# Routing of an expert layer: the token of each slot from a product of two tables, rows gathered by the experts, instead of scatters into a dispatch buffer

## The chip, the cores and the metric

The kernel runs on one core of a Trainium2 chip (trn2). The metric is the device time of one launch in microseconds. A profile is one execution taken by the hardware profiler. PE is TensorE (PEld its weight loads), DVE is VectorE, ACT is ScalarE, POOL is GpSimd, SP is the engine whose queue issues most DMAs; a line number such as L1040 is that of the kernel before.

## The reference

A decoder of two layers on 32 sequences of 128 tokens of width 256 (4096 tokens). The change touches the third of six steps, a mixture of 8 experts with two choices for each token and a capacity of 1024 slots for each expert (8192 slots):

```python
x = _layernorm(x + _L0_attn_ref(...))          # a gated linear recurrence
x = _layernorm(x + _L0_xattn_ref(x, ctx, ctx, ...))
x = _layernorm(x + _L0_ffn_ref(x, wg, w1, b1, w2, b2))   # the experts
x = _layernorm(x + _L1_attn_ref(...))
x = _layernorm(x + _L1_xattn_ref(x, ctx, mask, ...))     # needs keys and values of ctx
x = _layernorm(x + _L1_ffn_ref(...))

def _L0_ffn_ref(x, wg, w1, b1, w2, b2):
    ...
    scores = jax.nn.softmax(xt @ wg, axis=-1)
    topv, topi = jax.lax.top_k(scores, K)                # K = 2
    topv = topv / jnp.sum(topv, axis=-1, keepdims=True)
    flat = jax.nn.one_hot(topi.T, E, dtype=jnp.int32).reshape(K * N, E)
    locs = jnp.cumsum(flat, axis=0) - 1                  # place in the expert's queue
    pos = jnp.sum(locs * flat, axis=-1).reshape(K, N).T
    valid = pos < capacity                               # later tokens are dropped
    gate = topv * valid.astype(topv.dtype)
    disp = jnp.zeros((E, capacity, M)).at[topi, pos_c].add(xk)
    h = jax.nn.relu(jnp.einsum('ecm,emh->ech', disp, w1) + b1[:, None, :])
    y = jnp.einsum('ech,ehm->ecm', h, w2) + b2[:, None, :]
    out = jnp.sum(gate[..., None] * y[topi, pos_c], axis=1)
```

A slot that no token takes may hold any row: its result is never read, since the combination reads y only at slots of tokens, with gate 0 for dropped ones.

## The kernel before

The tokens are processed in 16 units of two sequences. Every engine runs its own program, in the order of the lists to which the parts are added (`add("tensor", ...)`), and waits on semaphores. There is no scheduler.

*First stage* (`a_sync` to `a_gpsimd`): both attentions of the first layer, as a software pipeline of 22 steps over 16 units with a lag of six. SP loads x and ctx and stores the turned context (`cF_d`) and the result (`x2_d`). The last matmul of a unit gives its eight routing logits a token (L656), and ScalarE reads them (L726). In steps 2 to 5 ScalarE also issues 32 DMAs (L749) that fill the dispatch buffer `disp_d` with zeros. A step of ScalarE begins with a square and a root (L688, L690), on which GpSimd's product (L846) and VectorE's scan (L801) follow.

*Routing* (`r_vector`): VectorE picks the two best experts of each token (L918 to L930), TensorE counts with two matmuls over the one-hots how many tokens stand ahead (`r_tensor`, L970 and L971), and VectorE turns that into the slot of each choice: `slot` and, with dropped tokens moved out of range, `slot2` (L957, L958; `slot_s` is its integer form). SP reads `x2_d` back in four loads (L1014), with the first experts' weights between them (L1090, L1091), and GpSimd issues 64 indirect DMAs (L1040), one for a choice and 128 tokens, that scatter rows of x2 to their slots in `disp_d`.

*Keys and values* (`kv_tensor`, `kv_scalar`, beside the routing): keys and values of the second cross attention for 16 units, each 16 matmuls on TensorE (L485, L493), two copies on ScalarE (L997, L998), and a store (L1027). ScalarE's copies of a unit wait for the store of the unit two before. TensorE's queue holds ranks first, then all 16 units; SP loads and stores for them after the loads of x2.

*Experts* (`m_sync` to `m_vector`): 16 tiles of 512 slots, two for each expert. SP waits for all scatters, then loads tiles from `disp_d` (L1101). TensorE turns a tile (L1141) and multiplies it with weights that VectorE has split into a high and a low part, eight pieces for each expert (`split_piece`, L1189 to L1193; the first eight stand in VectorE's queue right behind the routing). The rows of y are stored, and the next stage gathers them by slot (L1317).

## Time and profile before

| | us |
|---|---|
| runs | 1808.55, 1820.18, 1821.3 |
| median | 1820.18 |
| the profiled execution: its own time | 1811.28 |
| the profiled execution: span of the trace | 1809.5 |
| busy in it: PE, DVE, ACT, POOL | 1530.5, 1142.9, 771.9, 561.3 |

Times in rows of the trace count from the start of its span. "Idle before", and the name behind an arrow in a timeline, say how long the engine stood idle just before the instruction and what ended that; "issue" means that nothing the profile shows was waited for, "remote" that it names no engine of the core as the releaser.

### The profile page before, as it was taken

The page shows a single profiled execution, that of the slowest core. Times are in us where ns is not written, and L with a number is a line of the kernel's source. Part 1 is how long each engine was busy: PE and PEld are TensorE (multiplying, and loading weights), DVE is VectorE, ACT ScalarE, POOL GpSimd, SP SyncE. Part 2 cuts the span into 40 slices and gives each one's busy share as a digit, 9 for nine tenths or more (in the row PEclk, how much of TensorE's full clock was granted, in tenths as well). Part 3 has the DMA queues.
Part 4 walks back from the last instruction along what each step waited for, and adds up shares of the span by engine and source line. Part 5 has one row for each costly group of instructions (what it writes and reads, how often), then busy time and mean ns, then how long its engine had stood idle before and what let it go on. Part 6 is the DMA issues. An engine that isn't in the chain of part 4 may idle for free.

```text
span 1809.5 us, 34185 instructions
## 1 busy us (share of the span) xinstructions
PE 1530.5 (85%) x12614; PEld 1354.7 (75%) x12614; DVE 1142.9 (63%) x2367; ACT 771.9 (43%) x1463; POOL 561.3 (31%) x648
## 2 busy tenths in 40 slices
PE   3679884328999999995777776999999999999997
PEld 2567773217888899995666655888887999998997
DVE  2579996100555555543788863787786777767765
ACT  4567741002544444442344442544543444444442
POOL 1356652750000000003556521111110444444444
PEclk8789996759999999997999996999999999999999
DMA  6432216435022222302122224112212445554552
GB/s 217 139 107 70 87 47 207 168 115 199 12 93 94 94 93 93 105 28 89 53 70 71 73 72 140 56 59 72 71 46 61 102 103 106 121 109 90 108 108 66
DMA packets 136045, 172.56 MB, mean 95 GB/s; under 512 B 11186, under 2 KB 116892, under 8 KB 135396
## 3 DMA queue, kind: packets, MB, share of 16 engines
q1 hardware_dynamic: 125156, 145.89, 28.4%
q0 software_dynamic: 6144, 16.41, 2.9%
q10 hardware_dynamic: 4608, 8.39, 1.3%
q8 instruction: 92, 1.51, 0.4%
q14 instruction: 45, 0.37, 0.1%
HBM read 115.45 MB, written 55.57 MB: 95 GB/s over the span
## 4 chain that ended last, share of the span: by engine, by line
PE 39%; DVE 6%; issue 4%; DMA 2%; ACT 1%; POOL 1%; SPq 0%; DVEq 0%; POOLq 0%; ACTq 0%
PE psum L518 16%; PE psum L1699 3%; PE psum L1683 3%; PE psum L1341 2%; PE psum L1677 2%; PE psum L1660 2%; PE psum L485 2%; PE psum L493 2%; PE psum L477 1%; DVE arena_y L463 1%; DMA arena_x<-wT_d 1%; DVE arena_y L1465 1%; PE psum L1367 1%; PE psum L2060 1%; PE psum L1399 1%
## 5 line engine op out<-in xcount | busy, mean ns | idle before, releaser
L2040 POOL TENSOR_TENSOR d_g_parts<-arena_w,d_g_parts 128x512 fp32r<-128x512 f32 x128 | 165.7, 1295 | 240.2 <-ACT d_g_parts L2172 229.0
L518 PE MATMUL psum<-d_v_high,d_g_parts 128*128 128x256 f32 x1024 | 201.9, 281 | 1.8 <-DVE arena_x L1832 1.6
L518 PE MATMUL psum<-d_x_parts,d_v_high 128*128 128x256 f32 x1024 | 192.6, 287 | 5.2 <-issue 3.5
L518 PE MATMUL psum<-m_w_high,m_h_parts 128*128 128x256 f32 x1024 | 188.1, 284 | 0.0
L1167 ACT ACTIVATE arena_x<-psum,b_e 128x512 f32<-128x512 f32 x128 | 88.2, 689 | 195.1 <-PE psum L518 96.4
L518 PEld LDWEIGHTS psum<-d_v_high,d_g_parts 128*128 128x128 f32 x1024 | 166.0, 189 | 2.5 <-issue 1.8
L518 PEld LDWEIGHTS psum<-d_x_parts,d_v_high 128*128 128x128 f32 x1024 | 157.7, 190 | 10.9 <-issue 5.1
L518 PE MATMUL psum<-m_xF_parts,m_w_high 128*128 128x512 f32 x512 | 160.0, 394 | 2.1 <-DVE m_xF_parts L513 2.1
L518 PEld LDWEIGHTS psum<-m_w_high,m_h_parts 128*128 128x128 f32 x1024 | 160.8, 192 | 0.0
L2180 ACT ACTIVATE arena_y<-psum 128x512 f32<-128x512 f32 x128 | 76.6, 598 | 166.3 <-PE psum L518 166.1
L518 PE MATMUL psum<-m_w_low,m_h_parts 128*128 128x256 f32 x512 | 144.9, 283 | 0.0
L518 PE MATMUL psum<-d_vu_low,d_g_parts 128*128 128x256 f32 x512 | 144.2, 282 | 0.0
L518 PE MATMUL psum<-d_x_parts,d_vd_low 128*128 128x256 f32 x512 | 144.0, 281 | 0.0
L2269 DVE SCALAR_TENSOR_TENSOR psum<-arena_y,psum 128x512 f32<-128x512 f32 x128 | 88.5, 691 | 85.4 <-ACT arena_y L2180 85.2
L1310 POOL COPY c_idx_t<-slot_g 128x4 int32<-128x4 int32 (+1 forms) x16 | 2.9, 182 | 446.9 <-POOLq L362 446.8
L518 PEld LDWEIGHTS psum<-m_xF_parts,m_w_high 128*128 128x128 f32 x512 | 96.3, 191 | 21.9 <-issue 2.5
L513 DVE TENSOR_TENSOR m_h_parts<-arena_x,m_h_parts 128x512 fp32r<-128x512 f32 x128 | 84.6, 687 | 44.2 <-ACT m_h_parts L1171 44.2
L1771 ACT ACTIVATE arena_x<-psum,arena_x 128x1024 f32<-128x1024 f32 x64 | 71.2, 1112 | 92.8 <-PE psum L1683 92.8
L485 PE MATMUL psum<-arena_x,arena_w 128*128 128x256 f32 x128 | 35.6, 428 | 79.8 <-ACT arena_x L998 58.2
L513 DVE TENSOR_TENSOR m_xF_parts<-psum,m_xF_parts 128x512 fp32r<-128x512 f32 x32 | 20.5, 682 | 129.2 <-ACT m_xF_parts L1178 129.2
L2275 DVE TENSOR_TENSOR arena_w<-psum,arena_x 128x512 f32<-128x512 f32 x128 | 88.5, 691 | 21.1 <-DMA arena_x<-wT_d 16.6
L518 PE MATMUL psum<-m_xF_parts,m_w_low 128*128 128x512 f32 x256 | 100.6, 393 | 0.0
(262 smaller groups left out, 3824.8 us busy)
## 6 DMA issues: line engine op xcount, KB each, us to landing
arena_x<-wT_d SPq DMA_DIRECT2D x128, 256.0 KB
arena_y<-in_L_ffn_w SPq DMA_DIRECT2D x16, 1024.0 KB, 8.0
disp_d<-arena_w ACTq DMA_DIRECT2D x32, 256.0 KB
x_d<-arena_x SPq DMA_DIRECT2D x32, 256.0 KB, 2.3
kv_d<-arena_x SPq DMA_DIRECT2D x16, 512.0 KB
arena_x<-disp_d SPq DMA_DIRECT2D x16, 512.0 KB, 8.5
y_d<-arena_x SPq DMA_DIRECT2D x16, 512.0 KB, 8.9
arena_x<-kv_d SPq DMA_DIRECT2D x16, 512.0 KB, 3.2
```

What stands on the lines that cost most here:

```text
L485: ins = nc.tensor.matmul(dst[:, m * T:(m + 1) * T], w[name][:, c, m * P:(m + 1) * P], src[:, c, :], start=(c == 0), stop=(c == NC_ - 1))
L493: ins = nc.tensor.matmul(dst[:, b * D:(b + 1) * D], src[:, c, b * S:(b + 1) * S], w[name][:, c, :], start=(c == 0), stop=(c == NC_ - 1))
L513: return nc.vector.tensor_tensor(dst, src, high.bitcast(F32), ALU.subtract)
L518: ins = nc.tensor.matmul(dst, left[a_], right[b_], start=start and k == 0, stop=stop and k == 2, skip_group_check=True)
L1167: nc.scalar.activation(M["hr"][:, m % 4, :], bank(2 + m % 4), ACT.Relu, bias=b1_e[:, (u.c // 2) % 2, m:m + 1]).then_inc(m_hs, 1)
L1683: ins = nc.tensor.matmul(bank(4 + quad % 2)[:, j * S:(j + 1) * S], X["k"][rows, u.p, par, c * T + b * S:c * T + (b + 1) * S], X["q"][rows, ...
L1699: ins = nc.tensor.matmul(bank(7)[32 * quad:32 * quad + 32, (kind * NC_ + c) * S:(kind * NC_ + c + 1) * S], left, X["eT"][:, b, at:at + S], ...
L1771: nc.scalar.activation(X["eT"][:, b, half * 1024:(half + 1) * 1024].rearrange("p (q n) -> p q n", q=2), psum[:, 4:6, :], ACT.Exp, scale=HD ...
L2040: nc.gpsimd.tensor_tensor(K["gP"][:, s % 4, 1], K["g"][:, s % 2], K["gP"][:, s % 4, 0].bitcast(F32), ALU.subtract).then_inc(d_gl, 1)
L2180: nc.scalar.activation(K["th"][:, s % 2], bank(2 + s % 4).rearrange("p (k t) -> p k t", k=2), ACT.Tanh, scale=0.5).then_inc(d_th, 1)
L2269: nc.vector.scalar_tensor_tensor(z, K["th"][:, s % 2].rearrange("p k t -> p (k t)"), 1.0, z, ALU.add, ALU.mult).then_inc(d_t, 1)
L2275: nc.vector.tensor_tensor(K["g"][:, s % 2], z, K["w"][:, s // 4, 2 * (s % 4):2 * (s % 4) + 2, :] .rearrange("p k t -> p (k t)"), ALU.mult) ...
```

## The change

The dispatch buffer is gone: its zero fills, the loads of x2, the scatters, the wait of the tiles for them. In its place each slot gets the number of its token. A slot is 128 times a block plus a lane. VectorE makes, for each of the 64 pairs of choice and sequence, a one-hot of the lane of each token's slot (four instructions); GpSimd makes a table of 65 block limits, with the token's number where the limit is not above its slot (64 instructions); TensorE sums the products of the two over all 64 pairs (64 matmuls in four parts, placed between projections 6 to 10 of the keys and values). The difference of neighbouring columns is the token of each slot. GpSimd then gathers four times 128 rows of x2 for each tile.

Other work moves with that. The first experts' weights are loaded by SP in step 16 of the first stage; four of the turned contexts in step 17; TensorE projects unit 0 of the keys and values in step 20 of it, ahead of the last turn of x2; unit 1 comes ahead of the ranks. Their buffers are four deep instead of two. The last stores of keys and values are waited for ahead of the first expert matmul and no longer ahead of the first turn.

```diff
 # a_sync
+                if t.fixed and t.n == UNITS:
+                    m_weights(sp, Unit(0, 0))
+                    m_weights(sp, Unit(0, 2))
+                if t.fixed and t.n == UNITS + 1:
+                    for k in range(2):
+                        landed(sp, a_cst, Unit(0, 2 + k))
+                    for k in range(4):
+                        kv_load(sp, Unit(0, k, 4))
 # a_tensor
+                if t.fixed and t.n == UNITS + A_LAG - 2:
...
+                    kv_project(pe, Unit(0, 0, 4))
 # a_scalar
-                if t.fixed and 2 <= t.n < 6:
...
-                        act.dma_start(disp_d[k * n:(k + 1) * n, :].rearrange("(p r) d -> p (r d)", p=P),
-                                      zeros[:, :]).then_inc(s_prefill, 16)
 # r_vector
-            nc.vector.tensor_copy(slot_s[:, :, :], R["slot2"]).then_inc(r_slots, 1)
+            then(nc.vector.tensor_scalar(R["lane_i"], slot_g[:, :, :], P - 1, None, ALU.bitwise_and))
+            then(nc.vector.tensor_copy(R["lane"], R["lane_i"]))
+            n = KB // R_PARTS
+            for part in range(R_PARTS):
+                at = slice(part * n, (part + 1) * n)
+                nc.vector.tensor_tensor(R["lane_oh"][:, at, :], flat["lane"][:, at, None].broadcast_to([P, n, P]),
+                                        table("lane")[:, None, :].broadcast_to([P, n, P]),
+                                        ALU.is_equal).then_inc(r_oh, 1)
+            dve.wait_ge(r_sums, 1)
+            then(nc.vector.tensor_copy(R["sums"], bank(6)[:, 0:NB + 1]))
+            nc.vector.tensor_tensor(slot_row[:, :], R["sums"][:, 0:NB], R["sums"][:, 1:NB + 1],
+                                    ALU.subtract).then_inc(r_rows, 1)
+        def r_gpsimd(pool):
+            pool.wait_ge(r_v, RV_SLOT)
+            slot2 = R["slot2"].rearrange("p c b -> p (c b)")
+            n = KB // R_PARTS
+            for part in range(R_PARTS):
+                for j in range(part * n, (part + 1) * n):
+                    ins = nc.gpsimd.tensor_scalar(R["block_id"][:, j, :], table("block"), slot2[:, j:j + 1],
+                                                  table("token")[:, j % B:j % B + 1], ALU.is_le, ALU.mult)
+                ins.then_inc(r_id, 1)
+        def r_slot_rows(pe, part):
+            pe.wait_ge(r_oh, part + 1)
+            pe.wait_ge(r_id, part + 1)
+            n = KB // R_PARTS
+            for k in range(part * n, (part + 1) * n):
+                ins = nc.tensor.matmul(bank(6)[:, 0:NB + 1], R["lane_oh"][:, k, :], R["block_id"][:, k, :],
+                                       start=(k == 0), stop=(k == KB - 1))
+            if part == R_PARTS - 1:
+                ins.then_inc(r_sums, 1)
 # kv_tensor
+            for n in range(1, UNITS):
+                kv_project(pe, Unit(0, n, 4))
+                if n == 1:
+                    r_ranks(pe)
+                if 6 <= n < 6 + R_PARTS:
+                    r_slot_rows(pe, n - 6)
 # kv_scalar
-                landed(act, kv_st, u.back(2))
+                landed4(act, kv_st, u.back(4))
 # r_sync: the four loads of x2 and the weights between them
-                sp.dma_start(R["x"][:, at].rearrange("p u b d -> p (u b) d"),
...
 # the scatters (r_gpsimd)
-                        nc.gpsimd.indirect_dma_start(
-                            out=disp_d,
...
 # experts
+        def m_gpsimd(pool):
+            for k in range(2):
+                pool.wait_ge(a_st[k], 16 * per_parity)
+            pool.wait_ge(r_rows, 1)
+            for n in range(TILES):
+                u = Unit(0, n)
+                done(pool, m_T, u.back(2))
+                for q in range(MS):
+                    at = n * MS + q
+                    nc.gpsimd.indirect_dma_start(
+                        out=M["x"][:, u.p, q, :], out_offset=None, in_=x2_d.rearrange("b s d -> (b s) d"),
+                        in_offset=bass.IndirectOffsetOnAxis(ap=slot_row[:, at:at + 1], axis=0),
+                        ).then_inc(m_in[u.p], 16)
 # m_sync: the loads of tiles
-                    sp.dma_start(M["x"][:, u.p], disp_t[u.n]).then_inc(m_in[u.p], 16)
 # m_tensor
-            for k in range(2):
-                pe.wait_ge(kv_st[k], 16 * per_parity)
...
+                if t.fixed and t.n == 1:
+                    for k in range(4):
+                        pe.wait_ge(kv_st[k], 16 * (UNITS // 4))
```

TensorE, from the last turn but one of the first stage on, before (L477 turns, L656 logits, L970 and L971 ranks, L485 and L493 one projection):

```order
L477 MATMUL psum<-arena_w,arena_x 128x128 x4
L656 MATMUL psum<-w_route,arena_x 128x8 x4
L477 MATMUL psum<-arena_w,arena_x 128x128 x4
L656 MATMUL psum<-w_route,arena_x 128x8 x4
L970 MATMUL psum<-arena_x,arena_w 128x512
L971 MATMUL psum<-arena_x,arena_w 128x512
L485 MATMUL psum<-arena_x,arena_w 128x256 x4
L493 MATMUL psum<-arena_w,arena_x 128x256 x4
```

The same place of TensorE's queue now (L664 logits, L1000 and L1001 ranks):

```order
L477 MATMUL psum<-arena_w,arena_x 128x128 x4
L664 MATMUL psum<-w_route,arena_x 128x8 x4
L485 MATMUL psum<-arena_y,arena_w 128x256 x4
L493 MATMUL psum<-arena_w,arena_y 128x256 x4
L477 MATMUL psum<-arena_w,arena_x 128x128 x4
L664 MATMUL psum<-w_route,arena_x 128x8 x4
L485 MATMUL psum<-arena_y,arena_w 128x256 x4
L493 MATMUL psum<-arena_w,arena_y 128x256 x4
L1000 MATMUL psum<-arena_x,arena_w 128x512
L1001 MATMUL psum<-arena_x,arena_w 128x512
L485 MATMUL psum<-arena_y,arena_w 128x256 x4
L493 MATMUL psum<-arena_w,arena_y 128x256 x4
```

One projection has moved ahead of the last turn and the last logits, and one ahead of the ranks. Five projections (2 to 6) stand between the ranks and the first part of the slot sums, and then parts and projections take turns:

```order
L493 MATMUL psum<-arena_w,arena_y 128x256 x4
L1009 MATMUL psum<-arena_x 128x65 x16
L485 MATMUL psum<-arena_y,arena_w 128x256 x4
L493 MATMUL psum<-arena_w,arena_y 128x256 x4
L1009 MATMUL psum<-arena_x 128x65 x16
```

L1009 is a part of the slot sums, which TensorE had no counterpart of. VectorE at the end of the routing, before (L957 and L958 make slot2, L959 the integers for the scatters, L1189 and the next row begin the weight splits):

```order
L957 TENSOR_SCALAR arena_x<-arena_x 128x64
L958 TENSOR_TENSOR arena_x<-arena_x 128x64
L959 CAST slot_s<-arena_x 128x64
L1189 CAST m_piece<-arena_y 128x512
L513 TENSOR_TENSOR m_w_low<-arena_y,m_piece 128x512
```

And now (L975 are the one-hots, L979 and L980 the copy of the sums and their difference, L1211 the first weight split):

```order
L966 TENSOR_SCALAR arena_x<-arena_x 128x64
L967 TENSOR_TENSOR arena_x<-arena_x 128x64
L969 TENSOR_SCALAR arena_x<-slot_g 128x64
L970 CAST arena_x<-arena_x 128x64
L975 TENSOR_TENSOR arena_x<-arena_x,arena_w 128x2048 x4
L979 COPY arena_x<-psum 128x65
L980 TENSOR_TENSOR slot_row<-arena_x 128x64
L1211 CAST m_piece<-arena_y 128x512
```

The weight splits now stand behind the copy of the sums, which waits for the last part on TensorE.

## Rows read from the trace of the kernel before

**Rows 1.** Timeline, 292 to 455 us: start, duration, engine, line, output and input.

```profile
292.12 0.42 DVE L918 TENSOR_REDUCE arena_x<-logits 128x32 f32<-128x256 f32 x1 [3.75 <-ACT logits L726]
...
309.18 0.23 DVE L958 TENSOR_TENSOR arena_x<-arena_x 128x64 f32<-128x64 f32 x1
...
309.55 0.42 DVE L1189 CAST m_piece<-arena_y 128x512 fp32r<-128x512 f32 x1
...
310.65 1.22 POOL L1040 DMA_INDIRECT disp_d<-arena_x,slot_s  x1 [23.15 <-issue]
...
322.98 0.43 DVE L1193 CAST m_w_high<-m_piece 128x512 fp32r<-128x512 f32 x1
...
392.00 0.98 POOL L1040 DMA_INDIRECT disp_d<-arena_x,slot_s  x1 [0.30 <-issue]
...
449.96 1.94 PE L1141 MATMUL psum<-arena_w,arena_x 128*128 128x128 f32 x8 [6.59 <-DMA arena_x<-disp_d]
...
454.00 1.19 PE L518 MATMUL psum<-m_xF_parts,m_w_high 128*128 128x512 f32 x2 [2.10 <-DVE m_xF_parts L513]
```

**Rows 2.** Windows: us, busy (instructions) of each engine, granted clock, DMA share, GB/s.

```profile
292.00:310.00 18.00, 3.78 (x4) 1.17 (x4) 13.97 (x33) 1.60 (x3) 0.00 (x0) 0.50 0.97 321
...
340.00:376.00 36.00, 0.00 (x0) 0.00 (x0) 0.00 (x0) 0.00 (x0) 27.47 (x29) 0.55 0.29 103
```

**Rows 3.** Waits, 290 to 460 us: us in total, times, longest us.

```profile
ACT arena_x L997 <- remote: 72.6, 3, 41.7
...
PE psum L1141 <- DMA arena_x<-disp_d: 6.6, 1, 6.6
```

**Rows 4.** Timeline of TensorE: one unit's logits, and two successive projections' first halves.

```profile
279.29 1.06 PE L656 MATMUL psum<-w_route,arena_x 128*128 128x8 f32 x8 [0.69 <-ACT arena_x L719]
...
429.37 1.89 PE L485 MATMUL psum<-arena_x,arena_w 128*128 128x256 f32 x8
...
432.83 1.89 PE L485 MATMUL psum<-arena_x,arena_w 128*128 128x256 f32 x8
```

**Rows 5.** Waits of ScalarE, 20 to 110 us.

```profile
ACT arena_x L688 <- issue: 22.8, 4, 6.4
```

**Rows 6.** Timeline of GpSimd: its first product of four steps of the first stage.

```profile
77.57 1.26 POOL L846 TENSOR_TENSOR arena_x<-arena_x 128x512 f32<-128x512 f32 x1 [6.25 <-ACT arena_x L690]
98.13 1.26 POOL L846 TENSOR_TENSOR arena_x<-arena_x 128x512 f32<-128x512 f32 x1 [6.91 <-ACT arena_x L690]
...
128.37 1.27 POOL L846 TENSOR_TENSOR arena_x<-arena_x 128x512 f32<-128x512 f32 x1 [0.38 <-ACT arena_x L690]
142.04 1.27 POOL L846 TENSOR_TENSOR arena_x<-arena_x 128x512 f32<-128x512 f32 x1 [0.42 <-ACT arena_x L690]
```

**Rows 7.** Groups by line and form, GpSimd: busy us, mean ns, idle before.

```profile
L855 POOL TENSOR_TENSOR arena_x<-arena_x 128x512 f32<-128x512 f32 x16 | 20.3, 1270 | 26.9 <-DVE arena_x L801 26.9
...
L861 POOL TENSOR_TENSOR arena_x<-arena_x 128x256 f32<-128x256 f32 x16 | 11.7, 732 | 6.3 <-DVE arena_x L764 6.3
...
L471 POOL TENSOR_TENSOR X_st<-X_st,minus_half 128x2 f32<-128x2 f32 x16 | 11.2, 701 | 197.9 <-DVE X_st L451 197.8
```

**Rows 8.** Groups by line and form, VectorE: 2048 and 512 elements.

```profile
L1854 DVE TENSOR_REDUCE arena_x<-psum 128x16 f32<-128x2048 f32 x32 | 73.3, 2290 | 39.5 <-PE psum L1660 39.5
...
L947 DVE TENSOR_TENSOR arena_x<-arena_x 128x512 f32<-128x512 f32 x1 | 0.7, 692 | 0.0
```

**Rows 9.** Timeline, 114 to 117 us: VectorE and GpSimd at once.

```profile
114.58 1.35 POOL L846 TENSOR_TENSOR arena_x<-arena_x 128x512 f32<-128x512 f32 x1 [0.29 <-ACT arena_x L690]
...
114.90 1.57 DVE L787 TENSOR_TENSOR arena_x<-arena_x 128x508 f32<-128x508 f32 x1
```

**Rows 10.** Timeline of the later stage: the last of four gathers and the first use.

```profile
850.09 0.95 POOL L1317 DMA_INDIRECT arena_y<-y_d,c_idx_t  x1 [0.30 <-issue]
...
853.33 1.80 DVE L1465 SCALAR_TENSOR_TENSOR arena_y<-arena_y,gates 128x256 f32<-128x256 f32 x4 [0.75 <-DMA arena_y<-y_d,c_idx_t]
```

**Rows 11.** Waits of TensorE in the experts, 454 to 840 us.

```profile
PE psum L1141 <- DMA arena_x<-disp_d: 3.9, 6, 0.9
```

More of the change, by code:

```diff
@@ L91, in constants @@
         "base": row(np.arange(E0) * CAP),
+        "lane": row(np.arange(P)),
+        "block": row(P * np.arange(SLOTS // P + 1)),
+        "token": np.arange(P)[:, None] + S * np.arange(B)[None, :],
     }
@@ L676, in step @@
                     to_feature(bank(2), A["x"][:, u0.p]).then_inc(aT_x, 1)
+                if t.fixed and t.n == UNITS + A_LAG - 2:
+                    for read in (a_tha, a_thx, a_xF, a_cF):
+                        pe.wait_ge(read, UNITS)
+                    pe.wait_ge(s_late, 16 * N_LATE)
+                    kv_project(pe, Unit(0, 0, 4))
             pipelined(pe, UNITS, A_LAG, step)
@@ L883, in decoder @@
         arena_x.reset()
+        R["lane_oh"] = arena_x.take([P, KB, P])
+        R["block_id"] = arena_x.take([P, KB, NB + 1])
+        KV = {"kv": arena_x.take([P, 4, 2, NC_ * T])}
         for n in ("eq", "rk", "l2"):
@@ L892, in decoder @@
             R[n] = arena_x.take([P, B])
-        for n in ("posk", "basek", "valid", "slot", "slot2"):
+        for n in ("posk", "basek", "valid", "slot", "slot2", "lane"):
             R[n] = arena_x.take([P, TOP0, B])
-        R["x"] = arena_x.take([P, UNITS, UB, D])
+        R["lane_i"] = arena_x.take([P, KB]).bitcast(I32).rearrange("p (c b) -> p c b", c=TOP0)
+        R["sums"] = arena_x.take([P, NB + 1])
+        arena_y.reset(10240)
+        KV["cF"] = arena_y.take([P, 4, NC_, T])
         r_v = sem("r_v")
-        r_ex, r_rank, r_slots = sem("r_ex"), sem("r_rank"), sem("r_slots")
-        r_in, r_sc = ([sem(f"{n}_{k}") for k in range(4)] for n in ("r_in", "r_sc"))
-        R_CHUNK = UNITS // 4
-        RV_ONEHOT, RV_GAP = 11, 12
+        r_ex, r_rank, r_oh, r_id, r_sums, r_rows = sem("r_ex"), sem("r_rank"), sem("r_oh"), sem("r_id"), sem("r_sums"), sem("r_rows")
+        R_PARTS = 4
+        RV_ONEHOT, RV_GAP, RV_SLOT = 11, 12, 30
         per_parity = UNITS // 2
@@ new lines, in decoder, with kv_load, kv_project @@
+        kv_in, kv_st = ([sem(f"{n}_{k}") for k in range(4)] for n in ("kv_in", "kv_st"))
+        kv_p, kv_s = sem("kv_p"), sem("kv_s")
+        def kv_load(sp, u):
+            done(sp, kv_p, u.back(4))
+            sp.dma_start(KV["cF"][:, u.c % 4].rearrange("p c t -> p (c t)"), cF_d[u.n]).then_inc(kv_in[u.c % 4], 16)
+        def kv_project(pe, u):
+            landed4(pe, kv_in, u)
+            done(pe, kv_s, u.back(2), 2)
+            project_features(bank(2 + 2 * u.p), "L1_xattn_Wk", KV["cF"][:, u.c % 4])
+            project_rows(bank(3 + 2 * u.p), "L1_xattn_Wv", KV["cF"][:, u.c % 4]).then_inc(kv_p, 1)
@@ L980, in kv_tensor @@
         def kv_tensor(pe):
-            for s, per in ((a_dec, 1), (a_thx, 1), (a_xF, 1), (a_cF, 1), (a_vs, 1), (a_qr, 1), (a_qp, 2), (a_kt, 2), (a_r2, 1),
-                           (a_sc, 1), (a_lg, 1)):
+            for s, per in ((a_dec, 1), (a_vs, 1), (a_qr, 1), (a_qp, 2), (a_kt, 2), (a_r2, 1), (a_sc, 1),
+                           (a_x1F, 1), (a_x2F, 1), (a_lg, 1)):
                 pe.wait_ge(s, UNITS * per)
-            pe.wait_ge(s_late, 16 * N_LATE)
-            def step(u):
-                landed4(pe, kv_in, u)
-                done(pe, kv_s, u.back(2), 2)
-                project_features(bank(4 + u.p), "L1_xattn_Wk", KV["cF"][:, u.c % 4])
-                project_rows(bank(6 + u.p), "L1_xattn_Wv", KV["cF"][:, u.c % 4]).then_inc(kv_p, 1)
@@ L1017, in r_sync @@
[L1017 removed]
             def step(t):
                 u0, u2 = t.at(0, UNITS), t.at(2, UNITS)
[L1021 to L1024 removed]
+                if u0 and u0.n >= 4:
+                    kv_load(sp, u0)
                 if u2:
                     done(sp, kv_s, u2, 2)
[L1027 removed]
@@ L1046, in decoder @@
+            for n in range(UNITS + 2):
+                step(Unit(0, n, 4))
         add("vector", r_vector)
+        add("gpsimd", r_gpsimd)
         add("scalar", r_scalar)
         add("scalar", kv_scalar)
-        add("tensor", r_tensor)
         add("tensor", kv_tensor)
         add("sync", r_sync)
-        add("gpsimd", r_gpsimd)
         MT = 512
@@ L1091, in m_weights @@
             sp.dma_start(M["w"][:, buf, 1].rearrange("p (c d) -> p c d", c=HC), w2_e[v.div(2)]).then_inc(m_w[buf], 16)
+        def m_gpsimd(pool):
[11 more added lines that the diff above has]
+                        ).then_inc(m_in[u.p], 16)
         def m_sync(sp):
-            for k in range(4):
-                sp.wait_ge(r_sc[k], 16 * 4 * (UNITS // 4))
             def step(t):
-                u = t.at(0, TILES)
-                if u and not (u.fixed and u.n >= TILES):
-                    done(sp, m_T, u.back(2))
-                    sp.dma_start(M["x"][:, u.p], disp_t[u.n]).then_inc(m_in[u.p], 16)
                 v = t.back(-2)
@@ L1233, in decoder @@
         add("sync", m_sync)
+        add("gpsimd", m_gpsimd)
         add("tensor", m_tensor)
```

70 lines of the change are left out of this document (14 added, 56 removed).

## The prediction

> **What bounds the kernel now.** I read the timeline across the two ends of the routing stretch first, then the windows inside it, then its waits, and only then the prices of single instructions. The change rebuilds what lies between the last logits and the first expert matmul, so I measure that as one length: VectorE begins on the logits at 292.12 us and the first expert matmul starts at 454.00 [rows 1], 161.9 us. TensorE does little in it: not one matmul from 340 to 376 us [rows 2]. What runs through the hole is GpSimd: 64 scatters, the first at 310.65 and the last at 392.00 [rows 1], one each 1.29 us. They are waited for twice. Directly: a tile of an expert is loaded only when all scatters have landed, and TensorE waits 6.6 us for the first tile at the end [rows 3]. Indirectly: the sixteen key/value projections, which have nothing to do with routing, stand still meanwhile. ScalarE's copy of a projection waits until the store of the projection two before it has reported, and three such waits, put down as "remote", hold 72.6 us, the longest 41.7 [rows 3]; TensorE waits for ScalarE. Where nothing holds them, the projections come one each 3.46 us (429.37 to 432.83 [rows 4]). So the stretch is not work but a queue of waits, and 16 x 3.46 = 55 us of projections are the floor under it.
>
> The second place is the ramp of the first stage. ScalarE issues the 32 zero fills itself, in four groups, and after each it starts its next square late: 22.8 us in four waits that end in "issue" [rows 5]. The steps around them are long: GpSimd's first product of a step starts at 77.57 and again at 98.13, 20.6 us apart, against 13.7 in the settled loop (128.37 to 142.04) [rows 6].
>
> **The change, part by part.** From here on times are counted from VectorE's start on the logits (0 is 292.12 us of the trace before).
>
> *Zero fills gone.* The four stalls stand in the chain from square to product, scan, layernorm, TensorE and back to ScalarE, so a step shrinks by the stall in it: that of 20.6 us, with the longest stall of 6.4, to 14.2, still not under the 13.7 of the settled loop, which is what would be late next; the earlier steps carry fewer units and have more room. I count all 22.8 us. If something else is late there the gain goes to nothing. The 4 MB of weights and four context tiles are now issued by SP in the last steps of this stage, and behind them in SP's queue stand the context loads of the last two units. At the 321 GB/s of the window from 292 to 310 [rows 2], in which the same weights are loaded now, 4.2 MB are 13 us. SP issues a context tile a step or more (13.7 us) before TensorE turns it; that cover makes the cost nothing, and without it 13 us. The projection of unit 0 now stands ahead of the last turn of x2 on TensorE: +3.5, no cover counted. The stage: -19.3.
>
> *Tables.* VectorE's chain to slot2 is the same, and ends at 17.3 (row at 309.18 [rows 1]). GpSimd then builds its table in 64 instructions of 65 elements. No row shows this instruction. A sum takes 732 ns at 256 elements and 1270 at 512 [rows 7]: 2.10 ns an element over 0.19 us, so 0.33 us at 65. Below it lies the fixed part alone, 0.19; above it the power of two elements, 0.70, and at the far end the 512-element sum, 1.27. I take 0.33, since a compare and a product are nearer to a sum than to a power: 21.2 us. VectorE's four one-hots are 128x2048; the row of that length is a reduction, 2.29 us [rows 8]: 9.2 us. The two don't run freely side by side: VectorE's maximum at 114.90, with two inputs in SBUF, takes 1.57 us under a GpSimd product [rows 9], where such an instruction takes 0.69 alone [rows 8], and ends as if it had begun when the product ended. So I add the one-hots to the table: GpSimd is done at 17.3 + 21.2 + 9.2 = 47.7, its four parts at 31.8, 37.1, 42.4 and 47.7. If nothing collides, 9 us earlier; nothing makes it dearer than the sum.
>
> *TensorE.* Projection 1 and the ranks end at 8.9 as the ranks do before; projections 2 to 6 take 17.3, to 26.2; then TensorE waits for part 0 until 31.8. All that is queued behind it, projections 7 to 15 included, is late by these 5.6 us. A part is 16 products; the logits' four products with 8 columns take 1.06 us [rows 4], 0.265 each, so a part takes 4.2. With a projection between them the parts end at 36.0, 43.7, 51.4 and 59.1; parts 1 to 3 of the table are there when asked for, the last with 7.2 us to spare. VectorE's copy and difference, 0.5, give the rows of all slots at 59.6. Projections 10 to 15 take 20.8, to 79.9, ScalarE's last two copies 1.1, and turning, copying and splitting the first tile 4.0, as from 449.96 to 454.00 [rows 1]: 85.0. TensorE now waits for the last stores just ahead of the first expert matmul; I add 1, at most 5. So 86 against 161.9: -75.9.
>
> *What this hides.* VectorE waits for the sums ahead of its eight weight splits, which took 13.9 us (309.55 to 323.4 [rows 1]): done at 73.5, 6.4 ahead of the last projection. GpSimd's first tile is four gathers. In the later stage four gathers of y are issued 1.3 us apart, and the data of the one issued at 850.09 are used at 853.33 [rows 10]: the first tile is there at about 68, 13 ahead. Without projections 10 to 15 beside them both would be on the path.
>
> *Experts.* The tiles came from SP, behind its other waits, and TensorE waited 3.9 us for six of them [rows 11]. Now GpSimd waits only for the buffer, a tile ahead. A tile takes it 5.1 us, and the 16 tiles have up to (850 - 454)/16 = 24.8 us each [rows 1, 10]. -3.9; bounds 0 and -3.9. Later stages are unchanged.
>
> Sum: -19.3 - 75.9 - 3.9 = -99.1 on the profiled execution's own 1811.3 (span 1809.5 and 1.8 around it), 1712.2. The median of the runs shown is 1820.2, 8.9 above that execution; the lowest is 1808.6. I put 1715, between the two levels.
>
> **Rivals**, from the forecast of 1715.
>
> 1. *The table is dear.* At 0.70 us an instruction GpSimd ends at 71.3 instead of 47.7; the last part ends at 75.5, 16.4 later: 1731. For it: a power costs 0.70 for two elements [rows 7], so the price depends on the operation. Against it: the sums lie on one line. The Trainium skill (GPSIMD Engine Reference, section 3.1, Elementwise) says that data-dependent branching costs some 12 cycles an element. If the compare branched, that would be an estimated 0.65 us on top of 0.19 at the 1.2 GHz of its section 1, and the time 1740; no row of this trace has a compare on GpSimd.
>
> 2. *The table decides and the kernel is slower.* One mechanism, in the same place: TensorE's queue stops at the first part, and all projections behind it. After the 7.2 us of slack the 99 us are used up at 0.33 + 106.3/64 = 2.0 us an instruction; at 2.3 the time is 118.9 above the forecast, 1834. Only a price per element like that of the power speaks for it; no plain sum of up to 512 elements reaches 1.3 us [rows 7].
>
> 3. *The gathers hold the projections as the scatters did.* The first eight, from 59.6 to some 73, run beside projections 10 to 13. For it speak the "remote" waits [rows 3]. Against it: four buffers for the stores instead of two, and eight transfers instead of 64. At worst all 13 us: 1728. The Trainium skill (DMA: Bandwidth & Descriptors, Queues, rings and completion order) says that a completion increment lands only after every earlier write of its DMA engine, across its queues. By that rule stores and loads of the projections would report late beside gathers too; that rows 3 show reports 41.7 us late agrees with it, though not with how long.
>
> 4. *The ramp gains nothing.* For it: a step without zero fills, from 98.13 to 114.58 [rows 6, 9], still took 16.5 us, with no stall in it. Against it: the stalls sit in ScalarE's own order of work. 1715 + 22.8 = 1738.
>
> **How the numbers follow.** Forecast 0.70; rival 1 0.12; rival 2 0.02; rival 3 0.08; rival 4 0.08. Low end: table and one-hots don't collide (-5.6), and some of the stretch's start is faster, at the profiled execution's level: 1698. High end: rival 1 or 4 at the level of the median, 1735 to 1743, with part of another: 1752. What a measurement of this kernel can tell from no change is about 1%; only rival 2, or mishaps for which no row speaks, lead there: faster 0.96, same 0.02, slower 0.02.
>
> **What would show it.** The logits done some 19 us earlier, near 273; the first expert matmul 86 us behind them; 64 table instructions near 0.33 us, and table or one-hots stretched while both run; TensorE waiting once for a part of the table, some 6 us; no "remote" waits at the key/value copies; no waits for tiles in the experts. I am wrong if TensorE waits at every part (rivals 1 and 2), if key/value copies wait for stores behind the sums (rival 3), or if steps of the ramp stay near 20 us (rival 4).

## The result, and the profile after

Over ten executions each, the changed kernel takes 1711.98 us (1707.20 to 1720.44) against 1817.83 us (1808.55 to 1822.86): ratio 0.943, 95% interval 0.9407 to 0.9453. The profiled execution took 1709.68 us, its span is 1707.9, 101.6 under the span before. The forecast was 1715 us, faster.

The two ends of the routing stretch, from the timeline of the changed kernel (start, duration, instruction, and the idle time ahead with what ended it), to be laid beside [rows 1]:

```profile
265.83 0.42 DVE L927 TENSOR_REDUCE arena_x<-logits 128x32 f32<-128x256 f32 x1 [4.52 <-ACT logits L739]
...
281.46 44.68 POOL L989 TENSOR_SCALAR arena_x<-arena_w,arena_x 128x65 f32<-128x65 f32 x64 [21.02 <-DVE arena_x L967]
...
281.94 8.94 DVE L975 TENSOR_TENSOR arena_x<-arena_x,arena_w 128x2048 f32<-128x2048 f32 x4
...
298.91 7.06 PE L1009 MATMUL psum<-arena_x 128*128 128x65 f32 x32 [8.71 <-POOL arena_x L989]
...
310.74 3.68 PE L1009 MATMUL psum<-arena_x 128*128 128x65 f32 x32
...
317.76 3.68 PE L1009 MATMUL psum<-arena_x 128*128 128x65 f32 x32
...
326.29 3.76 PE L1009 MATMUL psum<-arena_x 128*128 128x65 f32 x32 [1.33 <-POOL arena_x L989]
...
330.08 0.23 DVE L979 COPY arena_x<-psum 128x65 f32<-128x65 f32 x1 [39.20 <-PE psum L1009]
...
352.45 1.09 PE L1163 MATMUL psum<-arena_w,arena_x 128*128 128x128 f32 x8 [1.18 <-ACT arena_x L1043]
355.64 0.70 PE L518 MATMUL psum<-m_xF_parts,m_w_high 128*128 128x512 f32 x2 [2.10 <-DVE m_xF_parts L513]
```

The logits come at 265.83 instead of 292.12, and the first expert matmul 89.8 us behind them instead of 161.9. What follows it takes 1352.3 us (355.64 to 1707.9) instead of 1355.5. So:

| term | forecast | measured |
|---|---|---|
| up to the logits | -19.3 | -26.3 |
| logits to first expert matmul | -75.9 | -72.1 |
| the rest | -3.9 | -3.2 |
| sum | -99.1 | -101.6 |

Two terms missed by 7.0 and 3.8 us, in opposite directions; that the sum is only 2.5 us off is in part luck. First the second term: the table took 44.7 us where 30.4 was forecast (21.2 of its own, 9.2 of the one-hots), and TensorE waited 8.7 us for the first part instead of 5.6. It also worked slowly behind the wait: part 0 takes 7.06 us, parts 1 and 2 take 3.68. The windows of TensorE say why (busy time, granted clock, DMA share, GB/s):

```profile
290.00:296.00 6.00, 0.20 (x1) 0.92 0.52 175
296.00:302.00 6.00, 3.09 (x15) 0.50 0.00 0
302.00:308.00 6.00, 6.00 (x25) 0.50 0.00 1
308.00:314.00 6.00, 6.00 (x42) 0.94 0.21 77
```

After the pause the granted clock is 0.50, the 1.2 of its two levels of 1.2 and 2.4 GHz, until about 308. In the first stage the ramp is gone, as GpSimd's first products of each step show, beside [rows 6]:

```profile
74.82 1.67 POOL L850 TENSOR_TENSOR arena_x<-arena_x 128x512 f32<-128x512 f32 x1
88.85 1.27 POOL L850 TENSOR_TENSOR arena_x<-arena_x 128x512 f32<-128x512 f32 x1 [0.39 <-ACT arena_x L703]
102.56 1.27 POOL L850 TENSOR_TENSOR arena_x<-arena_x 128x512 f32<-128x512 f32 x1 [0.37 <-ACT arena_x L703]
116.21 1.27 POOL L850 TENSOR_TENSOR arena_x<-arena_x 128x512 f32<-128x512 f32 x1 [0.42 <-ACT arena_x L703]
```

The product that stood at 142.04 is at 116.21; no step is over 14.1 us.

### The profile page after: what moved, and what is told of

It is laid out like the page before. It is cut to its first block, busy times and chain, and to the rows that moved or that the text cites. A ratio compares the mean times of both kernels' runs of the same rounds, so it can differ in the third digit from the quotient of the medians.

```text
span 1707.9 us, 34289 instructions
## 1 busy us (share of the span) xinstructions
PE 1528.6 (90%) x12742; PEld 1360.6 (80%) x12742; DVE 1160.4 (68%) x2374; ACT 771.6 (45%) x1463; POOL 611.1 (36%) x711
## 4 chain that ended last, share of the span: by engine, by line
PE 45%; DVE 5%; issue 4%; ACT 1%; POOL 1%; DMA 0%; DVEq 0%; SPq 0%; POOLq 0%; ACTq 0%
PE psum L518 20%; PE psum L1722 4%; PE psum L1706 3%; PE psum L1364 3%; PE psum L1700 2%; PE psum L1683 2%; PE psum L485 2%; PE psum L493 2%; PE psum L477 2%; DVE arena_y L463 1%; DVE arena_y L1488 1%; PE psum L2083 1%; PE psum L1390 1%; PE psum L1677 1%; DVE C_st L437 1%
## 5 line engine op out<-in xcount | busy, mean ns | idle before, releaser
L1189 ACT ACTIVATE arena_x<-psum,b_e 128x512 f32<-128x512 f32 x128 | 88.2, 689 | 188.9 <-PE psum L518 86.7
L1117 POOL DMA_INDIRECT arena_x<-x_d,slot_row x64 | 66.2, 1034 | 262.5 <-PE psum L1163 242.1
L2195 ACT ACTIVATE d_g_parts<-arena_w 128x512 fp32r<-128x512 f32 x128 | 80.3, 627 | 51.5 <-DVE arena_w L2298 51.5
L518 PEld LDWEIGHTS psum<-m_w_low,m_h_parts 128*128 128x128 f32 x512 | 98.2, 192 | 0.0
```

What stands on the lines that cost most here:

```text
L518: ins = nc.tensor.matmul(dst, left[a_], right[b_], start=start and k == 0, stop=stop and k == 2, skip_group_check=True)
L1117: nc.gpsimd.indirect_dma_start(out=M["x"][:, u.p, q, :], out_offset=None, in_=x2_d.rearrange("b s d -> (b s) d"), in_offset=bass.IndirectO ...
L1189: nc.scalar.activation(M["hr"][:, m % 4, :], bank(2 + m % 4), ACT.Relu, bias=b1_e[:, (u.c // 2) % 2, m:m + 1]).then_inc(m_hs, 1)
L2195: nc.scalar.activation(K["gP"][:, s % 4, 0], K["g"][:, s % 2], ACT.Copy).then_inc(d_gh, 1)
```

## The experiments

Ratios are against the kernel before, run on the same chip; the changed kernel's own is 0.943.

**The table: price or collision?** The one-hots first, GpSimd's table behind them.

```diff
             pool.wait_ge(r_v, RV_SLOT)
+            pool.wait_ge(r_oh, R_PARTS)
```

> The changed kernel with GpSimd's table held back until VectorE's four one-hots are done. Two readings of the 6.85 us that the second instruction of GpSimd's table took. Collision (VectorE's back-to-back two-input instructions keep GpSimd off): every one of the 64 instructions takes 0.57 to 0.59 us, the table runs from +25.1 to +61.6 us and ends within 1.5 us of the changed kernel's +60.4; total within 2 us of it. First use (a price paid once when such an instruction starts): one instruction still takes 6 to 7 us, the table ends at +67 to +68, total 6 to 8 us above the changed kernel.

And a look at single forms: 20 instructions at the start.

```diff
+            for k in range(4):
+                nc.gpsimd.tensor_scalar(form[:, 0, k, 0:NB + 1], table("block"), table("block")[:, k:k + 1],
+                                        table("token")[:, k:k + 1], ALU.is_le, ALU.mult)
...
```

> The changed kernel with 20 more GpSimd instructions at its start, where VectorE is idle: four each of the table's form (65 columns, two operands from columns), the same with 33 and with 128 columns, with 65 columns and two constants, and a sum of two tables of 65 columns. The prediction took 0.33 us for 65 columns from the line through 256 and 512 columns of two-input sums. If the form with operands from columns is dear in itself, the constants' form and the sum take 0.3 to 0.35 us and the table's 0.57; if the fixed price of any instruction is higher than that line says, all of 65 columns take 0.5 to 0.6 us and 33 columns hardly less (0.5); if it is a price by column, 33 columns take 0.3 and 128 take 1.1 us. The first use, with nothing on VectorE, shows whether an instruction of 6 to 7 us comes without a collision. The total is longer by the 12 to 20 us that stand ahead of the first stage, or not at all where that start waits for loads.

The table of the first run is one row of its timeline:

```profile
291.58 36.57 POOL L990 TENSOR_SCALAR arena_x<-arena_w,arena_x 128x65 f32<-128x65 f32 x64 [30.50 <-DVE arena_x L975]
```

36.57 us for 64 is 0.571 each; in the changed kernel the row of its line reads:

```profile
L989 POOL TENSOR_SCALAR arena_x<-arena_w,arena_x x64: 586/590/6852, 281.5 to 325.6; 128x65 f32<-128x65 f32 x64
```

(minimum, median, maximum in ns). One instruction of 6.85 us (from 282.09) ran into the one-hots, and the next took 2.43 us; without the collision the 64 are 8.1 us shorter together, nearly all of the 8.94 that the one-hots take. The table ends at +61.7, as this reading expected. The total was 1715.8 us, 0.9447 (0.9414 to 0.9480): the wait for the first part grew to 10.1 us. That is 3.8 us over the changed kernel's median, where within 2 were expected, but the intervals overlap. Collision, then. The second run settles the first use as well: with VectorE idle (18.4 to 25.3 us) the first four of the same form show no such instruction. These are its five forms (minimum, median, maximum in ns, and the first and last start), and what VectorE did beside the last two:

```profile
L387 POOL TENSOR_SCALAR form<-arena_w x4: 581/582/613, 18.6 to 20.3; 128x65 f32<-128x65 f32 x4
L390 POOL TENSOR_SCALAR form<-arena_w x4: 474/476/477, 20.9 to 22.3; 128x33 f32<-128x33 f32 x4
L393 POOL TENSOR_SCALAR form_w<-arena_w x4: 781/791/963, 22.8 to 25.1; 128x128 f32<-128x128 f32 x4
L396 POOL TENSOR_SCALAR form<-arena_w x4: 448/642/1145, 26.0 to 27.7; 128x65 f32<-128x65 f32 x4
L398 POOL TENSOR_TENSOR form<-arena_w x4: 312/312/702, 28.8 to 30.0; 128x65 f32<-128x65 f32 x4
```

```profile
26.68 0.71 DVE L798 SCALAR_TENSOR_TENSOR arena_x<-arena_x 128x512 f32<-128x512 f32 x1
27.31 1.25 DVE L802 TENSOR_TENSOR_SCAN arena_x<-arena_x,arena_w 128x512 f32<-128x512 f32 x1
28.60 0.69 DVE L807 TENSOR_TENSOR arena_x<-arena_x 128x508 f32<-128x508 f32 x1
```

By the medians the table's form (L387, L390, L393) costs (791 - 476)/95 = 3.3 ns a column over 0.37 us. The constants (L396) and the sum (L398) ran beside two-input instructions of VectorE, so their longest read as collisions again and their shortest as the price: 0.31 us for the sum, three times of four, and 0.45 for the constants, once. So the first reading comes nearest: the sum lies on the line of [rows 7] (0.31 against 0.33), and the form with operands from columns is dear in itself (0.58). The constants, at 0.45, are cheaper than columns but dearer than that reading had them. The total of this one execution, 1714.7, is 2.7 us over the changed kernel's median; 12 to 20 us were not added.

**What the wait costs.** First, both tables on VectorE.

```diff
+                then(nc.vector.tensor_tensor(R["block_id"][:, at, :], table("block")[:, None, :].broadcast_to(wide),
+                                             flat["slot2"][:, at, None].broadcast_to(wide), ALU.is_le))
+                nc.vector.tensor_tensor(R["block_id"][:, at, :], R["block_id"][:, at, :],
+                                        table("token")[:, tok, None].broadcast_to(wide), ALU.mult).then_inc(r_id, 1)
...
-        add("gpsimd", r_gpsimd)
```

> The changed kernel with the block table built by VectorE too: for each part of 16 columns one comparison and one product of 128 x 16 x 65 elements, then the one-hots of the part. At 1.12 ns an element (the one-hots of 128 x 2048 took 2.28 us) a part costs 1.16 + 1.16 + 2.28 = 4.6 us, so the parts are ready at +20.9, +25.6, +30.3 and +35 us after the logits, before TensorE gets to them (+24.3, +32, +40, +47). Theory (what the change left on the table is GpSimd's price of 0.57 us an instruction, beside one-hots that hold it off): TensorE waits for no part, the 8.7 and 1.3 us go and the slow stretch behind the first wait with them; first expert matmul at about +77 instead of +89.8 us, total about 12.5 us below the changed kernel, 1699 us or 0.936 of before. Rival (TensorE is bound by something else there, the projections' loads or copies, and would have lost the time anyway): within 3 us of the changed kernel, 0.943.

1702.0 us, 0.938 (0.9353 to 0.9407). TensorE's rows of its timeline (the logits are at 266.70):

```profile
291.13 3.68 PE L1005 MATMUL psum<-arena_x 128*128 128x65 f32 x32
...
298.16 3.68 PE L1005 MATMUL psum<-arena_x 128*128 128x65 f32 x32
...
305.19 3.68 PE L1005 MATMUL psum<-arena_x 128*128 128x65 f32 x32
...
312.21 3.68 PE L1005 MATMUL psum<-arena_x 128*128 128x65 f32 x32
...
338.35 1.09 PE L1158 MATMUL psum<-arena_w,arena_x 128*128 128x128 f32 x8 [1.18 <-ACT arena_x L1039]
341.55 1.19 PE L518 MATMUL psum<-m_xF_parts,m_w_high 128*128 128x512 f32 x2 [2.10 <-DVE m_xF_parts L513]
```

No part is waited for, and the first expert matmul comes at +74.9 instead of +89.8. Of these 15 us about 10 arrive at the end, where 12.5 were expected: the logits are 0.9 later, and the rest takes 1356.0 instead of 1352.3, part of it the slower TensorE that the third experiment looks at. Second, only the parts' place in TensorE's order.

```diff
-                if 6 <= n < 6 + R_PARTS:
-                    r_slot_rows(pe, n - 6)
+                if 9 <= n < 9 + R_PARTS:
+                    r_slot_rows(pe, n - 9)
```

> The changed kernel with only TensorE's order altered: the four parts of the routing product stand behind projections 9 to 12 instead of 6 to 9. If the cost was the wait of 8.7 us and the slow TensorE behind it, TensorE now gets to part 0 at +34.7 us (ready at +33.1), to part 1 at +42.4 (42.2), to part 2 at +50 (51.4) and to part 3 at +59 (60.4), so that 2 to 3 us of waits are left; the sums come at about +65 as before, the weight splits end at +79, and the first expert matmul at +80 to +81 instead of +89.8: 8 to 10 us below the changed kernel, 0.938 of before. If the ranks and sums decide by themselves (the splits and gathers behind them are what the experts wait for) it stays within 2 us of the changed kernel.

1705.4 us, 0.9408 (0.9377 to 0.9439). The waits fell to 2.4 us, and with the logits at 265.46 the first expert matmul came at +81.1, as expected:

```profile
346.56 1.19 PE L518 MATMUL psum<-m_xF_parts,m_w_high 128*128 128x512 f32 x2 [3.00 <-DVE m_xF_parts L513]
```

Of these 8.7 us the profiled executions keep 5.3, as what follows took 3.8 longer; the interval overlaps that of the changed kernel, and 8 to 10 were expected. Third, on top of both tables on VectorE, the experts' first tile turned ahead of the last projection; the wait for the last stores moves from TensorE to ScalarE with it.

```diff
+                if n == UNITS - 2:
+                    m_turn(pe, Unit(0, 0, 4))
...
-            pe.wait_ge(kv_s, 2 * UNITS)
```

> The version with both tables on VectorE, and besides the turn of the experts' first tile (eight transposes of 1.09 us, two copies of ScalarE, two splits of VectorE) set ahead of the last projection instead of behind it; the first experts' matmuls then wait only for the copies of the bank they write. In that version TensorE stood still 1.18 + 2.10 us ahead of the first expert matmul and then ran at a granted clock of 0.73 and 0.70 in 338 to 350 us. If those gaps are the cost, the first expert matmul comes at about +71 us after the logits instead of +74.9, with no wait over 0.6 us, the clock stays at 1.00 up to 350 us, which gives back 3 to 4 us more: 5 to 7 us below that version, 1696 us, 0.934 of before. Rival (the weight splits of VectorE or the gathers are as late as the turn): 0 to 2 us, 0.937.

1694.0 us, 0.9327 (0.9299 to 0.9355), the best of all. The first expert matmul comes at +71.7 without a wait, and 8 us are gained where 5 to 7 were expected. The window 340 to 350, first of the version with both tables on VectorE, then of this one:

```profile
340.00:350.00 10.00, 8.45 (x25) 0.66 0.22 69
```

```profile
340.00:350.00 10.00, 9.47 (x42) 1.00 0.22 77
```

In the first of the two, pauses of 1.18 and 2.10 us had gone ahead of the clock of 0.66; without them it stays at 1.00. In the changed kernel the same two pauses were followed by 0.81 in 354 to 358 and 0.76 in 358 to 362.

**The first stage.** The fills back, and the fills of the kernel before issued by SyncE.

```diff
+                if t.fixed and 2 <= t.n < 6:
...
+                    for k in range((t.n - 2) * part, (t.n - 1) * part):
+                        act.dma_start(disp_d[k * n:(k + 1) * n, :].rearrange("(p r) d -> p (r d)", p=P),
+                                      zeros[:, :]).then_inc(s_prefill, 16)
```

> The changed kernel with the 32 zero fills put back on ScalarE's queue in steps 2 to 5 of the first stage; they write a buffer that nothing reads. Theory (the fills' issue stops ScalarE, which the first stage waits for, and slows TensorE's clock with it): the logits come 20 to 26 us later, at 286 to 292 us instead of 266, and the total is 20 to 26 us longer, 1732 to 1738 us or 0.956 of before. Rival (the ramp gains nothing without them; the 26 us came from the loads and waits that the change moved out of the first stage): logits at 266 to 270, total within 4 us of the changed kernel, 0.943 to 0.945.

> The kernel before with its 32 fills issued by SyncE in steps 2 to 5 instead of by ScalarE, all else as it was. Two readings of what the fills cost: the issue (a full queue stops the engine that issues, and ScalarE is the one that the stage waits for), then with SyncE as issuer the steps fall to 9 to 14 us, the logits come 15 to 26 us sooner than at 292, and the total is 1790 to 1803 us, 0.988 of before; or the writing itself (8.4 MB beside the loads of x and ctx), then the loads queue behind the fills on SyncE as well, steps stay at 13 to 20 us and the total is within 6 us of before, 0.997 to 1.003.

With the fills back: 1744.1 us, 0.9597 (0.9558 to 0.9637), and the four waits of [rows 5] again:

```profile
ACT arena_x L705 <- issue: 23.3, 4, 6.5
```

Its logits are at 295.10, 29.3 later than without; expected were 20 to 26. With SyncE as issuer: 1791.4 us, 0.9877 (0.9836 to 0.9918), logits at 264.05 instead of 292.12, no such wait at ScalarE, though the same bytes are written. The first rows on the logits, with the fills back and with SyncE as issuer:

```profile
295.10 0.42 DVE L940 TENSOR_REDUCE arena_x<-logits 128x32 f32<-128x256 f32 x1 [4.52 <-ACT logits L743]
```

```profile
264.05 0.42 DVE L917 TENSOR_REDUCE arena_x<-logits 128x32 f32<-128x256 f32 x1 [2.97 <-ACT logits L734]
```

The issue on ScalarE was the cost, not the writing. Both ways it comes to 28 to 29 us at the logits, more than its own 22.8, and to 32 and 25 us in the medians. Leaving the fills out of the kernel before was not tried, since it would read rows that nothing has written.

Unit 0's projection taken out of the first stage again:

```diff
-                if t.fixed and t.n == UNITS + A_LAG - 2:
...
-                    kv_project(pe, Unit(0, 0, 4))
...
-            for n in range(1, UNITS):
+            for n in range(UNITS):
```

> The changed kernel with unit 0's projection taken out of the first stage and put first in the routing stage, as in the kernel before. The prediction counted 3.5 us for it ahead of the logits. If it pays those, the logits come 3.5 us sooner here and the first expert matmul at the same time: total unchanged, 0.943. If it stood in time in which TensorE was idle anyway, the logits stay within 1 us of 265.8 and what follows is later by 0 to 3.5 us, as TensorE's wait of 8.7 us for the first part shrinks by 3.46 us and takes it up: total within 2 us. If it also kept TensorE's clock up, the stage's last step runs here at a granted clock under 1.00, the last matmul of the logits takes up to 1.88 us instead of 1.06, and the logits are later by 1 to 3 us: total 1 to 4 us longer, 0.944 to 0.945.

1719.2 us, 0.9468 (0.9434 to 0.9502). TensorE's timeline:

```profile
263.10 1.87 PE L664 MATMUL psum<-w_route,arena_x 128*128 128x8 f32 x8 [0.69 <-ACT arena_x L727]
266.00 3.75 PE L485 MATMUL psum<-arena_y,arena_w 128*128 128x256 f32 x8 [1.03 <-ACT logits L734]
...
275.33 1.02 PE L995 MATMUL psum<-arena_x,arena_w 128*128 128x512 f32 x2
...
303.20 7.06 PE L1004 MATMUL psum<-arena_x 128*128 128x65 f32 x32 [8.72 <-POOL arena_x L984]
```

The logits are only 0.6 us sooner (265.23): the projection stood in idle time and kept the clock up (the last logits take 1.87 at the lower clock, 1.06 in the changed kernel). What I expected behind it was wrong: the wait for part 0 did not shrink. The ranks stand behind two projections now, the first of them at the lower clock, and come 4.3 us later (276.19 against 271.85 for the second product); the table waits for the ranks, so all moved together, and the first expert matmul comes at +94.4 instead of +89.8. The medians differ by 7 us, though the intervals overlap.

**What held the projections before.** The prediction said: a copy waits for the store of two units before. Four kernels on that.

```diff
-... "kv": arena_x.take([P, 2, 2, NC_ * T])}
+... "kv": arena_x.take([P, 4, 2, NC_ * T])}
...
-                landed(act, kv_st, u.back(2))
+                landed4(act, kv_st, u.back(4))
```

> The kernel before with four buffers instead of two between ScalarE's copies of the projections and their stores. In it unit 2 waited 41.7 us and unit 3 another 23.5 us for the stores of units 0 and 1 while the scatters ran (310.65 to 392.00 us). Theory (a store's receipt comes back only with the scatters that are queued, however many buffers there are): units 2 and 3 now go ahead, unit 4 waits to about 376 and unit 5 to about 401 us, the last unit's copy comes two pitches (6.9 us) sooner than 443.4, the total is 5 to 8 us shorter, 0.996 of before. Rival (the two buffers were the whole hold; stores that are in flight together come back together within some us): no wait over 10 us, the last copy at about 385 to 390 us, the first expert then waits for the scattered rows, at about 406 instead of 454 us, and the total is 40 to 48 us shorter, 0.975.

Total 1818.6, 1.0005 (0.998 to 1.003): both readings fell. ScalarE's copies of units 0 to 4 in it:

```profile
327.51 0.60 ACT L997 ACTIVATE arena_x<-psum 128x512 f32<-128x512 f32 x1 [27.67 <-issue]
337.23 0.60 ACT L997 ACTIVATE arena_x<-psum 128x512 f32<-128x512 f32 x1 [8.63 <-remote]
378.59 0.60 ACT L997 ACTIVATE arena_x<-psum 128x512 f32<-128x512 f32 x1 [40.28 <-issue]
403.12 0.60 ACT L997 ACTIVATE arena_x<-psum 128x512 f32<-128x512 f32 x1 [23.44 <-remote]
404.09 0.60 ACT L997 ACTIVATE arena_x<-psum 128x512 f32<-128x512 f32 x1
```

The projections that the second, third and fourth of them wait for, from TensorE's timeline of the same run:

```profile
329.04 1.90 PE L493 MATMUL psum<-arena_w,arena_x 128*128 128x256 f32 x8
...
332.50 1.90 PE L493 MATMUL psum<-arena_w,arena_x 128*128 128x256 f32 x8
...
341.25 2.59 PE L493 MATMUL psum<-arena_w,arena_x 128*128 128x256 f32 x8
```

With four buffers the first four copies wait for no store at all, and are held as long as before, 6 to 59 us behind the ends of these rows. Next, ScalarE's loop written out, and the copies moved to VectorE:

> The kernel before with ScalarE's sixteen pairs of projection copies written out one after the other instead of in a loop of four; order, waits and work are the same. With four buffers ScalarE's copies of units 1, 2 and 3 came 6, 44 and 59 us after the projection they wait for had ended by the trace, though they waited for no store. Reading 1 (ScalarE's next instructions come late while the scatters run, and the loop's entry behind unit 3 is part of it): the holds of units 1 to 3 go or move to other units, total 10 to 48 us shorter, 0.975 to 0.995. Reading 2 (the hold is on something else that units 1 to 3 wait for): copies at the same places after the first scatter (+23, +66, +90 us), total within 4 us of before.

> The kernel before with the projections' copies done by VectorE (behind the splits of the first expert's weights, which end at about 323 us) instead of by ScalarE; buffers, stores and loads as they were. Reading 1 (what is held is ScalarE): VectorE's copies follow the projections at their 3.46 us pitch, apart from waits for stores, the last copy comes at 385 to 395 us instead of 443.9, the first expert matmul waits for the scattered rows at 406 to 410 us, total 40 to 48 us shorter, 0.975. Reading 2 (what is held is the projections' data: loads, stores and their receipts beside the scatters, whoever copies): units 2 and 3 are copied at about +66 and +90 us after the first scatter again, total within 6 us of before, 0.997 to 1.003.

1.0002 (0.9979 to 1.0025) and 0.9994 (0.9976 to 1.0013). In both, units 1 to 3 are copied 24 to 27, 66 to 71 and 90 us behind the first scatter, ScalarE or VectorE. Last, the scatters behind the projections:

```diff
             pool.wait_ge(r_slots, 1)
+            pool.wait_ge(kv_s, 2 * UNITS)
```

> The kernel before with its 64 scatters held back until the last projection's copy is done; nothing else is changed. Four runs left the copies of units 1 to 3 where they were, whatever copied or stored. If the scatters in flight are what holds them, the copies now follow each other every 3.46 us from 325 us on and the last comes at 377 to 385 us instead of 443.9; the scatters run from there for 82 us and the first expert matmul follows at 470 to 480 us instead of 454: total 16 to 26 us longer than before, 1.009 to 1.014. If the hold comes from something else that units 1 to 3 wait for, it is there again without a scatter: last copy at about 444, scatters to 526, first expert matmul at about 540 us, total 80 to 90 us longer, 1.047.

1832.2 us, 1.0078 (1.0054 to 1.0101): 16.5 us longer, at the low edge of the first expectation. ScalarE's first three copies and its last, with two buffers:

```profile
325.09 0.60 ACT L997 ACTIVATE arena_x<-psum 128x512 f32<-128x512 f32 x1 [27.12 <-PE psum L493]
328.55 0.60 ACT L997 ACTIVATE arena_x<-psum 128x512 f32<-128x512 f32 x1 [2.37 <-PE psum L493]
332.01 0.60 ACT L997 ACTIVATE arena_x<-psum 128x512 f32<-128x512 f32 x1 [2.38 <-PE psum L493]
...
377.46 0.60 ACT L997 ACTIVATE arena_x<-psum 128x512 f32<-128x512 f32 x1 [2.29 <-PE psum L493]
```

No hold is left. So the scatters in flight hold the copies; the stores' receipts are not the way. What the copies wait for is in the trace, which also records when semaphores are raised. In the kernel before, TensorE's own signal that a projection is done comes at 333.51, 376.32 and 400.86 for units 1 to 3, and their copies start 0.02 to 0.03 us behind it; the rows of these projections end 5.1, 44.4 and 62.4 us earlier. With the scatters last every such signal comes within 0.02 us of its row's end. So the three "remote" waits of [rows 3] are waits for TensorE and not for a store; the first of them, unit 1's, has no store two before it at all. Whether TensorE worked late while scatters were in flight (the ends of its rows are modelled) or only its signal came late, and why, stays open.

## Why the prediction came out as it did

*Zero fills.* The mechanism held, both ways; the 22.8 us of stalls were under-sized as a gain. The product of [rows 6] is 25.8 us earlier, and TensorE's granted clock in 60 to 100 us rose from 0.83 to 1.00. The +3.5 for unit 0's projection was wrong in kind: it costs 0.6 at the logits, and without it the first expert matmul is later. The way from that product to the logits is 0.5 shorter than before, not 3.5 longer. Together 3.0 + 0.5 + 3.5 are the 7.0 us of this term. Rival 4 (the ramp gains nothing) is refuted by the fills put back.

*Tables.* The step that failed is "a compare and a product are nearer to a sum": 0.571 us each instead of 0.33, nearer to rival 1's 0.70, with a table done at +60 instead of +47.7. The price of a sum was right (0.31). The addition of the one-hots held (8.1 of 9.2 forecast). The chain ahead of the table was 1.8 us shorter than taken (slot2 at +15.5 instead of +17.3), as TensorE did the ranks in 1.12 and 1.02 us instead of 2.07 and 1.91, at the upper level of its clock. The Trainium skill (SBUF — State Buffer, section "SBUF: two separate sides") says that a VectorE instruction with two inputs in SBUF and a GpSimd instruction share an exclusive lock, and that the later one blocks for a whole instruction. The 6.85 us instruction agrees, if the lock passes from one VectorE instruction to the next: one one-hot takes 2.3 us, the third of them ends at 288.63, and the instruction 0.31 us later. The estimate under rival 1 from the Trainium skill (GPSIMD Engine Reference, section 3.1, Elementwise: 12 cycles an element for branching, 0.84 us an instruction) doesn't agree: 3.3 ns a column were measured, and 12 cycles at the 1.2 GHz of its section 1 are an estimated 10.

*TensorE.* The wait of 5.6 us became 8.7, with a lower clock behind it that the prediction did not count: part 0 and projection 7 took 11.83 us, the next pair 7.02. But part 3, for which 7.2 us to spare were forecast, waits for the table once more (1.33 us). So the table's end sets the sums, and what TensorE lost behind its first wait did not delay them further. The sums come at +64.2 instead of +59.1, 5.1 late; from there to the first expert matmul it is 25.6 us instead of 26.9, as nothing waits for the stores. That is the 3.8 us. Rival 1's rule, the table's end and 4.2 us for the last part, gives +64.5: its mechanism is what happened, at a price between the forecast's and its own.

*What this hides; experts.* Splits (13.8 us) and gathers stayed hidden, and no tile is waited for: -3.2. Rival 2 is far off; rival 3 (gathers hold as scatters did) is false, the copies beside the gathers keep their 3.46 us, but for one of 3.90. That the scatters held the projections was right and now shown. How they did it was wrong: not by the stores' reports, but by TensorE's late signals. So [rows 3] are no evidence for the completion rule that rival 3 cited from the Trainium skill (DMA: Bandwidth & Descriptors, section "Queues, rings and completion order").

## What to carry to other kernels

An engine that the pipeline waits for should not issue bulk transfers: moving the same 32 issues to SyncE gave 28 us at the end of the stage. A wait on TensorE can cost more than its length, as the lower clock behind the 8.7 us shows, so order its queue by when operands are ready and fill short pauses with other work. A mean over a few instructions can hide a collision: look at the shortest and longest as well. Before a wait is put down to a buffer, give it more buffers: here the time did not move.

## What the hardware showed unexpectedly

- Four back-to-back two-input instructions of VectorE, 2.3 us each, stretched one GpSimd instruction to 6.85 us, over three of them, and the next to 2.43.
- GpSimd's compare-and-product of 65 columns takes 0.58 us with operands from columns, where a sum of two inputs takes 0.31.
- While indirect scatters were in flight, TensorE's signals for finished projections came up to 62.4 us behind the ends of its rows, and the copies out of PSUM with them, on ScalarE or VectorE; beside the changed kernel's indirect gathers they came within 0.03 us.
